# Perceiver block with top-2 experts: the down product in split halves, a mask that isn't negated, padded reciprocals, no drain of GpSimd

### What does this kernel compute?

```python
# cross attention
q = (layernorm(x) @ Wq.T + bq); k = ctx @ Wk.T + bk; v = ctx @ Wv.T + bv
scores = einsum('bhnd,bhtd->bhnt', q, k) / sqrt(16) + mask[:, None]
x = x + (softmax(scores) @ v) @ Wo.T + bo
# state-space mixing: only the first sequence's result is used for all
proj = layernorm(x) @ W_in.T            # conv of 4 taps, softplus of dt, cumulative decay
norm = exp(cumA) * cumsum(exp(-cumA))
x = x + (ssd(...)[0] / norm) @ W_out.T
# experts
xf = layernorm(x).reshape(4096, 256)
top_w, sel = top_k(xf @ w_router.T, 2); top_w = softmax(top_w)
for e in range(8):
    h = silu(xf @ w_gate[e]) * (xf @ w_up[e])
    out = out + gates[:, e:e+1] * (h @ w_down[e])
x = x + out
```

### What was edited?

The mask is added with the opposite sign inside the maximum instead of being negated by GpSimd first. The tile of reciprocals `rp` has 128 rows, zero from row 32 on, and the product that expands it contracts over 128 rows. In ScalarE's order the copy of `rp` comes after the copy of the first transposed probabilities; in VectorE's order of step b = 3 the attention output is taken before the softplus series. During tiles 4 to 27 of the first block the down weights pass once through SBUF in 24 pieces of 512 columns: ScalarE makes the high part, GpSimd the low part, and both go to HBM. The second block holds the high parts in SBUF and reads the low part of each slot's expert (768 KB) from HBM, double buffered; the down product takes three products of split operands, with `h` split as well. Both blocks end without GpSimd's drain.

```diff
-        block = own.enter_context(nc.Block())
+        block = own.enter_context(nc.Block(no_gpsimd_drain=True))
...
+            def load_piece(k):
+                at_least(sp, raw_low, k)
+                sp.dma_start(raw, wdf[:, bass.ds(PIECE * k, PIECE)]).then_inc(raw_in, 16)
+            def store_piece(k):
+                sp.wait_ge(raw_low, k + 1)
+                sp.dma_start(d_high[:, bass.ds(PIECE * k, PIECE)], raw_hi).then_inc(raw_out, 16)
+                sp.dma_start(d_low[:, bass.ds(PIECE * k, PIECE)], raw_lo).then_inc(raw_out, 16)
...
-                        last = mm(M[:, o:o + P], cst(e)[0:2 * H, a * P:(a + 1) * P], rp[:, :])
+                        last = mm(M[:, o:o + P], cst(e)[:, a * P:(a + 1) * P], rp[:, :])
...
+            def piece_high(k):                                   # ScalarE, in step b = 1
+                act.wait_ge(raw_in, 16 * (k + 1))
+                at_least(act, raw_out, 32 * k)
+                copy(raw_hi.bitcast(F32R), raw).then_inc(raw_high, 1)
...
+                    if runs(nxt[0]):
+                        take_probs(*nxt, 0)
                     if runs(i):
                         take_rp(i, b)
-                    if runs(nxt[0]):
-                        take_probs(*nxt, 0)
...
-                    V.tensor_tensor_reduce(sm[:, g, :], SC[g][:, 0:S], msk[:, b, :], 1.0, 3.0e38, ALU.add, ALU.min,
+                    V.tensor_tensor_reduce(sm[:, g, :], SC[g][:, 0:S], msk[:, b, :], -1.0, 3.0e38, ALU.add, ALU.min,
...
+                    if runs(i):
+                        take_output(i, b)
                     if b == 3 and runs(i - 1):
                         softplus_series(i - 1, 1, len(ATANH))
-                    if runs(i):
-                        take_output(i, b)
...
-            def negate_mask(i, b):
-                held(pool, (con_in, 16), (msk_in[b], 64 * (i + 1)))
-                G.tensor_scalar(msk[:, b, :], msk[:, b, :], -1.0, None, ALU.mult).then_inc(mask_done, 1)
...
+            def piece_low(k):                                    # GpSimd, in step b = 2
+                pool.wait_ge(raw_high, k + 1)
+                at_least(pool, raw_out, 32 * k)
+                G.tensor_tensor(raw_lo.bitcast(F32R), raw, raw_hi, ALU.subtract).then_inc(raw_low, 1)
...
+            def load_low(t, s):                                  # second block, SyncE
+                e = nc.sync.value_load(expert_of(t), min_val=0, max_val=E - 1)
+                at_least(sp, y_ready, t - 1)
+                sp.dma_start(dl[:, s].rearrange("p c n -> p (c n)").bitcast(F32).unsqueeze(1),
+                             d_low.rearrange("p (e n) -> p e n", e=E)[:, bass.ds(e, 1)]).then_inc(dl_in[s], 16)
...
                 for c in range(FC):
-                    last = mm(YB[:, 0:D], hT[:, c, :], wd[:, bass.ds(e, 1), c, :].rearrange("p o n -> p (o n)"),
-                              c == 0, c == FC - 1)
+                    last = product(YB[:, 0:D], [h[:, c, :] for h in hT],
+                                   (wd[:, bass.ds(e, 1), c, :].rearrange("p o n -> p (o n)"), dl[:, s, c, :]),
+                                   c == 0, c == FC - 1)
...
-            def take_h_rest(t):
+            def take_h(t):
+                at_least(act, y_ready, t)
+                act.wait_ge(hT_ready, 2 * t + 1)
+                high(flat(hT[0][:, 0:4, :]), HB[0][:, :], hT_high)
                 act.wait_ge(hT_ready, 2 * t + 2)
-                at_least(act, y_ready, t)
-                nc.scalar.activation(flat(hT[:, 4:FC, :]), HB[1][:, 0:2 * P], ACT.Copy).then_inc(hT1_done, 1)
+                high(flat(hT[0][:, 4:FC, :]), HB[1][:, 0:2 * P], hT_high)
...
-                V.tensor_copy(flat(hT[:, 0:4, :]), HB[0][:, :]).then_inc(hT0_done, 1)
+                dve.wait_ge(hT_high, 2 * t + 2)
+                low(flat(hT[1][:, 0:4, :]), HB[0][:, :], flat(hT[0][:, 0:4, :]), hT_done)
+                low(flat(hT[1][:, 4:FC, :]), HB[1][:, 0:2 * P], flat(hT[0][:, 4:FC, :]), hT_done)
```

More of the change, by code:

```diff
@@ L35 @@
 assert NSLOT % 2 == 1
+PIECE = 2 * D
+PIECES = E * FC * D // PIECE
 TPE = TOK // P
@@ L78, in perceiver @@
     table = nc.dram_tensor("slot_table", (P * TCOL, 4), I32).ap()
+    d_high = nc.dram_tensor("d_high", (P, E * FC * D), F32).ap()
+    d_low = nc.dram_tensor("d_low", (P, E * FC * D), F32).ap()
     keep = ExitStack()
@@ L83, in perceiver @@
         wu = keep.enter_context(nc.sbuf_tensor("wu", [P, E, NH, F], F32))
-        wd = keep.enter_context(nc.sbuf_tensor("wd", [P, E, FC, D], F32))
+        wd = keep.enter_context(nc.sbuf_tensor("wd", [P, E, FC, D], F32R))
         par = keep.enter_context(nc.sbuf_tensor("par", [P, NPAR], F32))
@@ L97, in cst, with attend @@
             return con[:, a:b]
-        attend(nc, xd, ctxd, ctxl, maskd, pard, wxbcd, cond, padd, wgd, wud, wdd, zbuf, table, outd, con, cst, wg, wu, wd,
+        attend(nc, xd, ctxd, ctxl, maskd, pard, wxbcd, cond, padd, wgd, wud, wdd, d_high, d_low, zbuf, table, outd, con, cst, wg, wu, wd,
                par, tab, info, tab_in, info_done, w_in, wd_in)
         spare = [par[:, TCOL * 4:], con[:, CCOL["er"][0]:CCOL["tris"][1]]]
-        experts(nc, zbuf, outd, cst, spare, wg, wu, wd, tab, info, tab_in, info_done, w_in, wd_in)
+        experts(nc, zbuf, outd, cst, spare, wg, wu, wd, d_low, tab, info, tab_in, info_done, w_in, wd_in)
 def runs(i):
     return not isinstance(i, int) or 0 <= i < NT
-def attend(nc, xd, ctxd, ctxl, maskd, pard, wxbcd, cond, padd, wgd, wud, wdd, zbuf, table, outd, con, cst, wg, wu, wd,
+def attend(nc, xd, ctxd, ctxl, maskd, pard, wxbcd, cond, padd, wgd, wud, wdd, d_high, d_low, zbuf, table, outd, con, cst, wg, wu, wd,
            par, tab, info, tab_in, info_done, w_in, wd_in):
@@ L144, in attend @@
         ident, ones = cst("ident"), cst("ones")
-        room = wd[:, :, :, :].rearrange("p e c d -> p (e c d)")
+        room = wd[:, :, :, :].rearrange("p e c d -> p (e c d)").bitcast(F32)
         used = [0]
@@ L175, in attend @@
         ou = sb("ou", [P, NH, P])
-        rp = sb("rp", [2 * H, P])
+        rp = sb("rp", [P, P])
         vl = sb("vl", [P, NH, B])
         kl = part(NH * B).rearrange("p (a n) -> p a n", a=NH)
+        raw, raw_hi, raw_lo = part(PIECE), part(PIECE), part(PIECE)
         xt, z1 = part(D), part(D)
@@ L227, in attend @@
         RK = M[:, 2 * H:2 * H + E]
+        raw_in, raw_high, raw_low, raw_out = sem("raw_in"), sem("raw_high"), sem("raw_low"), sem("raw_out")
         par_in, con_in, ctl_in, pad_in = sem("par_in"), sem("con_in"), sem("ctl_in"), sem("pad_in")
@@ L235, in attend @@
         x2_out, blank_out = sem("x2_out"), sem("blank_out")
-        vl_ready, vl_done, last_done, mask_done = sem("vl_ready"), sem("vl_done"), sem("last_done"), sem("mask_done")
+        vl_ready, vl_done, last_done = sem("vl_ready"), sem("vl_done"), sem("last_done")
         k_ready, k_done, v_ready, v_done = sem("k_ready"), sem("k_done"), sem("v_ready"), sem("v_done")
@@ L239, in attend @@
         pt_ready, pt_done = sem("pt_ready"), sem("pt_done")
-        own_done = sem("own_done")
+        own_done, blank_rows = sem("own_done"), sem("blank_rows")
         rec_done, pl_done, px_done = sem("rec_done"), sem("pl_done"), sem("px_done")
@@ L278, in steps, with with_pieces @@
             for i in range(NT - 3, NT + 3):
+                tile(i)
+        def with_pieces(eng, tile):
+            for i in range(4):
+                tile(i)
+            tile(4, 0)
+            with eng.Fori(5, 4 + PIECES) as i:
+                tile(i, i - 4)
+            for i in range(4 + PIECES, NT + 3):
                 tile(i)
@@ L335, in load_expert, with tile @@
                 sp.dma_start(wu[:, one], wud[:, one]).then_inc(w_in, 16)
-            def tile(i):
+            wdf = wdd.rearrange("p e c d -> p (e c d)")
+            def load_piece(k):
[5 more added lines that the diff above has]
+                sp.dma_start(d_low[:, bass.ds(PIECE * k, PIECE)], raw_lo).then_inc(raw_out, 16)
+            def tile(i, k=None):
+                if k is not None:
+                    load_piece(k)
                 for b in range(TB):
@@ L347, in tile @@
                         load_x(i + 3)
+                if k is not None:
+                    store_piece(k)
             tile(0), tile(1), tile(2)
@@ L351, in _ @@
             sp.wait_ge(vl_done, 3)
-            with sp.Fori(3, 3 + E) as i:
-                tile(i)
+            tile(3)
+            load_expert(0)
+            tile(4, 0)
+            load_expert(1)
+            with sp.Fori(5, 3 + E) as i:
+                tile(i, i - 4)
                 load_expert(i - 3)
-            with sp.Fori(3 + E, NT - 3) as i:
-                tile(i)
-            for i in range(NT - 3, NT):
+            with sp.Fori(3 + E, 4 + PIECES) as i:
+                tile(i, i - 4)
+            for i in range(4 + PIECES, NT):
                 tile(i)
@@ L361, in _ @@
             sp.wait_ge(px_done, 2 * B)
+            sp.wait_ge(raw_out, 32 * PIECES)
             for e in range(E):
```

(85 more changed lines are left out.)

### What does the profiler show before the change?

The page is one execution under the profiler, slowest core; times in us unless marked ns, Lnnn a source line. Parts: engine busy times, 40 slices in busy tenths (PEclk is TensorE's granted clock), DMA queues, the critical chain, the costliest instruction groups (busy, mean ns, idle before and its releaser), DMA issues. The chain is left out here.

```text
span 1573.4 us, 52396 instructions
## 1 busy us (share of the span) xinstructions
PE 1463.1 (93%) x15242; PEld 1306.0 (83%) x15243; DVE 1093.2 (69%) x3895; ACT 951.7 (60%) x2387; POOL 918.4 (58%) x1505
## 2 busy tenths in 40 slices
PE   6979999999999999999999998569999999999997
PEld 6858888888888888888888887359999999999996
DVE  3647777777777777777777777446767766766664
ACT  4716666666666666666666666046666666666663
POOL 4616666666666666666666665236555566565563
PEclk9969999999999999999999999579999999999999
DMA  5302533433322322222222221412222222222222
GB/s 179 80 11 73 155 101 108 152 102 109 79 65 72 79 65 72 78 65 72 78 65 73 78 65 36 172 36 37 37 33 37 37 35 35 37 34 36 37 34 27
DMA packets 81413, 109.05 MB, mean 69 GB/s; under 512 B 17104, under 2 KB 59088, under 8 KB 81200
## 3 DMA queue, kind: packets, MB, share of 16 engines
q1 hardware_dynamic: 65680, 89.63, 20.1%
q0 software_dynamic: 15680, 18.76, 7.7%
HBM read 90.50 MB, written 18.55 MB: 69 GB/s over the span
## 5 line engine op out<-in xcount | busy, mean ns | idle before, releaser
L697 ACT ACTIVATE wd<-wd,nmx 128x257 f32<-128x257 f32 x512 | 254.8, 500 | 88.3 <-DVE nmx L833 84.7
L833 DVE CUSTOM_DVE_ANT_0 wd<-sc,wd 128x257 f32<-128x257 f32 x512 | 188.6, 423 | 65.3 <-PE sc L375 57.9
L1550 POOL DMA_INDIRECT out<-par,oi x71 | 112.9, 1590 | 169.2 <-ACT par L1456 165.8
L1351 PE MATMUL y_p<-wd,hT 128*128 x852 | 195.5, 379 | 0.7 <-DVE hT L1511 0.7
L1485 DVE TENSOR_TENSOR gw_lo<-wg,gw_hi 128x1408 fp32r<-128x1408 f32 x71 | 115.4, 1625 | 115.4 <-ACT gw_hi L1429 115.4
L1202 POOL TENSOR_TENSOR ctx_lo<-wd,ctx_hi 128x516 fp32r<-128x516 f32 x128 | 165.2, 1291 | 49.0 <-ACT ctx_hi L673 45.6
L434 PE MATMUL pt<-con,wd 128*128 128x128 f32 x1024 | 163.6, 283 | 27.0 <-ACT wd L673 24.9
L1351 PEld LDWEIGHTS y_p<-wd,hT 128*128 128x128 f32 x852 | 159.5, 190 | 19.2 <-issue 0.9
L375 PE MATMUL k<-ctx_hi,wkh 128*128 128x256 f32 x512 | 159.1, 311 | 0.6 <-POOL ctx_lo L1202 0.6
L375 PE MATMUL v_p<-wvh,ctx_hi 128*128 128x256 f32 x512 | 158.2, 309 | 0.5 <-ACT y L673 0.5
L673 ACT ACTIVATE wd<-pt 128x512 f32<-128x512 f32 x256 | 151.6, 592 | 2.5 <-PE pt L434 1.8
(11 more groups left out here) (191 smaller groups left out, 4319.8 us busy)
## 6 DMA issues: line engine op xcount, KB each, us to landing
wd<-in_ctx SPq DMA_DIRECT2D x128, 258.0 KB, 2.7
wd<-in_mask SPq DMA_DIRECT2D x512, 32.1 KB, 1.7
wd<-in_wd SPq DMA_DIRECT2D x8, 768.0 KB, 9.6
wg<-in_wg SPq DMA_DIRECT2D x8, 704.0 KB
wu<-in_wu SPq DMA_DIRECT2D x8, 704.0 KB
wd<-in_x SPq DMA_DIRECT2D x32, 128.0 KB, 2.1
xr<-in_x SPq DMA_DIRECT2D x32, 128.0 KB, 2.1
out<-x SPq DMA_DIRECT2D x32, 128.0 KB, 1.8
```

Of the source, the lines that this page charges most:

```text
L697: nc.scalar.activation(pr[:, g, :], sm[:, g, :], ACT.Exp, bias=nmx[:, g:g + 1], scale=-1.0, accum_out=rsum[:, g:g + 1]).then_inc(exp_done, 1)
L833: V.tensor_tensor_reduce(sm[:, g, :], SC[g][:, 0:S], msk[:, b, :], 1.0, 3.0e38, ALU.add, ALU.min, nmx[:, g:g + 1]).then_inc(max_done, 1)
L1351: return nc.tensor.matmul(out, lhsT, rhs, start=start, stop=stop)
L1550: G.indirect_dma_start(outd[:, :], bass.IndirectOffsetOnAxis(oi[:, s, 1:2].bitcast(U32), 0), yb[:, s, :], None, compute_op=ALU.add).then_i ...
```

### How fast was the old version?

| what | value |
|---|---|
| profiled execution: its time, its span | 1575.44 us, 1573.4 us |
| busy over the span: TensorE, VectorE, ScalarE, GpSimd | 93%, 69%, 60%, 58% |
| 500 to 900 us (first block): TensorE, VectorE, ScalarE, GpSimd busy | 382.03, 306.17, 264.46, 260.59 us |
| 980 to 1020 us (end of the first block): TensorE busy, granted clock | 22.56 us, 0.50 |
| 1100 to 1300 us (second block): TensorE, VectorE, ScalarE, GpSimd busy | 200.00, 139.15, 123.75, 117.77 us |
| same stretch: granted clock, DMA share, GB/s | 1.00, 0.23, 36 |
| 980 to 1000 us (down weights loaded): DMA share, GB/s | 0.83, 327 |
| last transfer of the first block issued; first ScalarE instruction of the second | 1022.78 us; 1029.34 us |

### What was expected?

TensorE was taken to bound both blocks, other engines mattering only where it waits for them. Savings of 31 us (down product), 20 (reorderings) and 2 (drains) sum to 53 us, giving 1521 us, between 1502 and 1548.

### Did it help?

New time over old: 0.9704, so faster.

The changed kernel takes 1528.56 us (median of 4 runs, 1525.41 to 1529.82), the kernel before 1574.66 us beside it: a ratio of 0.9704, with a 95% interval of 0.9687 to 0.9721. It is 46 us faster. The profiled execution took 1529.16 us, its span is 1527.2 us.

A forecast was written before the change was run, and what follows sets the result against it.

The forecast's parts named there:

- the down product: Second block: split operands take 2.32 us instead of 2.75, saving 0.43 us per slot, 31 us over 71 slots.
- the two reorderings: First block, step b = 3: both remove TensorE's 0.86 us idle before its second transposes; 26 us, of which 20 kept.
- the drains: Change of blocks: of 6.6 us between first block's last transfer and second block's start, missing drains may give 2 us.
- the padded product: First block: the padded contraction keeps its columns, so it gains nothing.
- the pieces: First block: they fit into idle time of ScalarE and GpSimd and a DMA share of 0.28, so cost nothing.
- The way to a slower kernel: Second block: the 768 KB stream stretches scatters from 4.58 to 8 us; kernel about 1600 us; chance of slower 0.08.
- The mask: First block: its negation leaves GpSimd, which TensorE hardly waits for, so it gains nothing.

### Why was the prediction right, and where its terms were off?

The forecast was 1521 us (1502 to 1548), from a sum of 53 us: 31 for the down product, 20 for the two reorderings, 2 for the drains. The kernel took 1528.56 us, 46 us less than before. The direction and the range held. The down product and the drains worked as said, in other sizes; the wait that the reorderings were to remove went, but others took most of its place; and two changes that were put at nothing, the padded product and the pieces, had an effect. That the sum came within 8 us is in part luck: the down product was put some 10 us too high, the drains some 4 us too low.

**Main cause.** The largest single part is the down product in split halves: with it alone put back to plain float32 the kernel took 1550.06 us, 21.5 us more. The pieces, which only serve this product, take 4.9 us of that back (1545.20 us with them left out as well), so 16.6 us are left. The first block gives about as much: it ends 17.2 us sooner in the trace, with the pieces in it. It needs the new orders of VectorE and ScalarE for that (1569.02 us with both put back), and the padded product has a share. The third part is the missing drain at the end of both blocks, 5.7 us when put back alone (1534.25 us).

**The down product: right per slot, too high in all.** The forecast took the new product from the key products, 18 instructions 0.12 us apart, and had 0.43 us less per slot. The trace has 6.87 us per slot after 7.32 us, 0.45 us. Over 71 slots that would be 32 us, but the stretch of the slots shrank by only 21.4 us. The step that failed is the one that multiplied the gain of a slot by the number of slots, as if no wait grew. A few gathers are issued late (in the kernel before too: GpSimd idle for 1.7 to 2.1 us before two of them, in place of 0.8 us); the shorter slot leaves less room for them, and the stream of 768 KB per slot lengthens their landing, 5.16 us for one that took 4.22 us without the stream. TensorE waited 7 times for a gather in place of 3 (one of them is the start of the block in each); without that start it is 7.8 us in place of 1.6. At the two longest of these waits, 2.20 and 2.34 us, the granted clock fell to 0.50 of full speed for a few microseconds, which cost some 1.5 us at the first of them (2.88 us for an up product in place of 1.93, 2.71 us for a down product in place of 2.14). With all but the first two of the 71 transfers of the stream left out the kernel took 1522.09 us, 6.5 us less, and the clock did not fall there.

**The way to a slower kernel.** The danger that was named was that the stream would stretch the scatters until the slots followed them at 8 us. It did not happen: the scatters waited for ScalarE's result and not for each other, and their median landing was 3.9 us after 3.8. The collision was real, but with the gathers: TensorE waited for six of them behind the start of the block, four that were issued late and two that were not.

**The reorderings: the wait was read rightly, what follows it was not.** The forecast had 0.86 us per tile, 26 us, and kept 20. The wait before the second transposes did go. But the same step now waits 0.47 us for the sum of the decays, which the softplus series feeds, and the issue at the loop's end, 0.37 us before, is 0.54 us behind it. The step that failed is the one that took a removed wait for time gained: the idle time of the step fell from 1.18 to 1.01 us only. A tile in the loop takes 29.1 us after 29.5, some 10 us over 25 tiles; 0.17 us of each is this idle time and 0.18 us the padded product. Of the 17.2 us by which the first block ends sooner, 5.0 come before the first tile's result is stored (122.98 us after 127.99), which the forecast had not counted. A part of these is chance: the kernel with plain down products runs the same code up to there and stored it at 124.56 us, as its first key products started 0.21 us apart until 19.8 us, those of the changed kernel 0.12 us apart. So the first block's total came near the forecast's 20 us by luck.

**The padded product: a gain, not nothing.** It was put at nothing, since its columns stay. They did, but what lies beside it got shorter: the gap from the last key product to it went from 0.21 to 0.12 us, as between the key products, and the time from its start to that of the next product from 1.08 to 0.99 us. That is 0.18 us per tile, some 6 us over 32 tiles (an estimate from the loop's tiles). Only its number of rows was changed, and the difference is the same in 26 tiles of each kernel.

**The mask: no gain seen.** It was not put back by itself. In one tile of each kernel laid side by side, TensorE's work beside the padded product and the idle time of step b = 3 takes the same within 0.1 us, so TensorE shows nothing from it in the loop, as was forecast.

**The pieces: not free.** They were priced at nothing, since ScalarE and GpSimd have idle time. Without them (and with plain down products) the kernel took 1545.20 us, with them 1550.06 us: they cost 4.9 us. GpSimd's low part of a piece (1.28 us) pushes the work behind it later, so that its laying out of the queries runs beside VectorE's softplus series, whose six small operations then take 1.46 us in place of 1.22; TensorE's wait behind them grows from 0.24 to 0.47 us. The Trainium skill, "SBUF — State Buffer", section "Who interferes with whom", says that a VectorE instruction with two inputs in SBUF contends with a GpSimd instruction that reads SBUF; the series has such inputs, and this trace agrees.

**The new order matters more than its own wait says.** With both orders put back and the pieces kept, the kernel took 1569.02 us, 40 us more. The idle time in the step b = 3 grew to 1.26 us of waiting and 0.42 us of issue, and in 15 tiles the granted clock behind it was 0.50 of full speed (1.2 in place of 2.4 GHz) for a few microseconds: such tiles took some 31.3 us, the others 29.7 us. In the changed kernel the waits of that step, 0.47 and 0.54 us, left the clock at 1.00. With VectorE's series and its end ahead of the attention output and ScalarE's order as changed, it was 1566.61 us: ScalarE then waits for the attention output one instruction later, and TensorE with it. So ScalarE's order gives little while the attention output is late; what it adds to VectorE's order was not run.

**The drains: too low.** They were put at 2 us. Put back alone, they lengthen the change of blocks from 9.4 to 14.2 us and the end from 2.6 to 6.8 us. The forecast had a term for the change of blocks only and none for the end of the kernel.

### What carries over to other kernels?

When an instruction is shortened in a loop whose transfers arrive just in time, multiply its gain by the turns only after setting the issue-to-use room of each transfer against the new turn, late ones too. When a wait on the bounding engine is removed, follow that engine to its next wait in the same step, and look for other work of the waiting queue that stands behind the same copy. Before a change is put at nothing, look at the gaps beside the instruction that it touches: in the trace before, 0.21 us lay ahead of the product over 32 rows and 0.12 us between the key products. Idle time of an engine is free only if the work put there does not push its other work beside a chain that someone waits for.

### What was not expected?

- The end of a block with GpSimd's drain costs 4.8 us between the blocks and 4.2 us at the end of the kernel in this program.
- Some indirect gathers are issued late, at about the same place of the second block whatever is around them: 2.41 to 2.43 us of issue after 1.73 or 1.74 us of idle time once in the kernel before, once in the changed one, and once with the stream left out. What makes them late was not found.
- A wait of TensorE right before the end of its loop seems to cost more than itself: behind a wait of 0.47 us, and behind one of 0.24 us as well, 0.54 us of issue precede the next products. In the kernel before, where the last products of the loop wait for nothing, it is 0.37 us.
- The clock can turn a small wait into a large one: with both orders put back, the tiles of one and the same execution took 29.7 us where it stayed at 1.00 and some 31.3 us where it fell behind the wait, and it fell in 15 of them.
